# Moving the small per-sequence work to other positions of an eight-position attention loop, with part of it given to GpSimd, VectorE and a transpose form

**Trace summary.** The page is one execution under the profiler, slowest core; times in us unless marked ns, Lnnn a source line. Parts: engine busy times, 40 slices in busy tenths (PEclk is TensorE's granted clock), DMA queues, the critical chain, the costliest instruction groups (busy, mean ns, idle before and its releaser), DMA issues.

```text
span 1031.0 us, 33697 instructions
## 1 busy us (share of the span) xinstructions
PE 954.4 (93%) x12282; PEld 713.2 (69%) x12282; DVE 862.4 (84%) x2212; ACT 835.7 (81%) x2693; POOL 674.6 (65%) x767
## 2 busy tenths in 40 slices
PE   3679999999999999999999999999999999999997
PEld 1456776776777677676777777677677767767775
DVE  6787898889888888998888889888988988887752
ACT  2478979798797979879788897979879797988974
POOL 2175667767676676667677666676767667676765
PEclk8798999999999999999999999999999999999999
DMA  6000000000000000000000000000000000000000
GB/s 202 1 2 2 3 7 0 5 0 0 5 0 5 0 0 5 0 5 0 5 0 0 5 0 5 0 5 0 0 5 0 5 2 2 7 2 7 2 7 7
DMA packets 9503, 7.94 MB, mean 8 GB/s; under 512 B 1896, under 2 KB 8176, under 8 KB 9456
## 3 DMA queue, kind: packets, MB, share of 16 engines
q1 hardware_dynamic: 9024, 7.04, 2.1%
q10 hardware_dynamic: 432, 0.26, 0.2%
HBM read 5.20 MB, written 2.10 MB: 7 GB/s over the span
## 4 chain that ended last, share of the span: by engine, by line
PE 39%; DVE 22%; issue 15%; ACT 12%; POOL 10%; DVEq 1%; DMA 0%; POOLq 0%; ACTq 0%
PE ps_s L951 12%; PE ps_mv L840 12%; POOL prob L240 8%; ACT prob L389 8%; PE ps_mv L981 7%; PE ps_t L967 7%; DVE negmax L669 4%; ACT probT L397 3%; DVE g_e L640 3%; DVE q_m L656 2%; DVE v_m L661 1%; DVE h_tok L560 1%; DVE gsum L635 1%; POOL rms L224 1%; DVE x_n L506 1%
## 5 line engine op out<-in xcount | busy, mean ns | idle before, releaser
L240 POOL TENSOR_TENSOR prob<-prob,fac 128x512 f32<-128x512 f32 x512 | 516.3, 1040 | 211.3 <-DVE fac L682 210.0
L389 ACT ACTIVATE prob<-ps_s,negmax 128x256 f32<-128x256 f32 x1024 | 480.5, 489 | 89.5 <-DVE negmax L669 89.4
L669 DVE TENSOR_REDUCE negmax<-ps_s 128x2 f32<-128x512 f32 x512 | 329.2, 681 | 42.4 <-PE ps_s L951 41.8
L397 ACT ACTIVATE probT<-ps_t 128x1024 f32<-128x1024 f32 x256 | 270.0, 1055 | 61.4 <-PE ps_t L967 61.4
L951 PE MATMUL ps_s<-k_m,q_m 64*128 64x256 f32 x2048 | 282.5, 397 | 35.4 <-DVE o_m L688 18.0
L981 PE MATMUL ps_mv<-probT,v_m 128*64 128x256 f32 x2048 | 246.7, 381 | 0.5 <-DVE v_m L661 0.3
L951 PEld LDWEIGHTS ps_s<-k_m,q_m 64*128 64x128 f32 x2048 | 179.9, 188 | 94.4 <-issue 42.3
L389 ACT ACTIVATION_READ_ACCUMULATOR prob<-ps_s,negmax 128x1 f32 x1024 | 227.3, 222 | 0.0
L981 PEld LDWEIGHTS ps_mv<-probT,v_m 128*64 128x64 f32 x2048 | 150.1, 137 | 74.1 <-issue 7.5
L967 PEld LDWEIGHTS ps_t<-ident,prob 64*128 64x128 f32 x4096 | 158.5, 139 | 42.3 <-issue 36.7
L967 PE MATMUL ps_t<-ident,prob 64*128 64x64 f32 x4096 | 179.3, 226 | 2.0 <-ACT probT L397 2.0
(11 more groups left out here) (126 smaller groups left out, 815.0 us busy)
## 6 DMA issues: line engine op xcount, KB each, us to landing
out<-xs SPq DMA_DIRECT2D x16, 128.0 KB, 1.8
xs<-in_x SPq DMA_DIRECT2D x1, 640.0 KB, 9.4
q_w<-in_qW SPq DMA_DIRECT2D x1, 512.0 KB, 5.3
k_w<-in_kW SPq DMA_DIRECT2D x1, 512.0 KB, 6.2
v_w<-in_vW SPq DMA_DIRECT2D x1, 512.0 KB, 7.0
v_b<-in_vb SPq DMA_DIRECT2D x1, 512.0 KB, 7.8
o_w<-in_oW SPq DMA_DIRECT2D x1, 512.0 KB, 8.3
w_gates<-in_W ACTq DMA_DIRECT2D x1, 256.0 KB, 3.4
```

Of the source, the lines that this page charges most:

```text
L240: pool.tensor_tensor(pr, pr, bc(fac[:, u * 4 + 2 * h:u * 4 + 2 * h + 2], T), ALU.mult).then_inc(s["scaled_ready"], 1)
L389: act.activation(prob[u][:, c * T:(c + 1) * T], ps_s[r][:, c * T:(c + 1) * T], ACT.Exp, bias=negmax[:, u * 4 + c:u * 4 + c + 1], accum_out ...
L397: act.activation(dst, ps_tt[:, :].rearrange("p (o i q) -> p o i q", o=2, q=64), ACT.Copy).then_inc(s["pT_ready"], 1)
L669: dve.tensor_reduce(negmax[:, u * 4 + 2 * h:u * 4 + 2 * h + 2], ps_s[r][:, h * 512:(h + 1) * 512].rearrange("p (c k) -> p c k", c=2), AX.X ...
```

**Timings so far.**

| | before |
|---|---|
| median of 3 runs | 1032.94 us (1031.33 to 1033.92) |
| the profiled execution's own time, and its span | 1032.79 us, 1031.0 us |
| mean granted TensorE clock | 0.986 |
| PE busy | 954.4 us (93%) |
| DVE busy | 862.4 us (84%) |
| ACT busy | 835.7 us (81%) |
| POOL busy | 674.6 us (65%) |
| chain that ended last, by engine | PE 39%, DVE 22%, issue 15%, ACT 12%, POOL 10% |
| scaling of prob, POOL (L240) | x512, mean 1040 ns |
| exponentials, ACT (L389) | x1024, mean 489 ns |
| copy of k into SBUF, ACT (L382), 128x256 out of PSUM | x127, mean 497 ns |
| root of two numbers per partition, POOL (L224) | mean 698 ns |

**Computes.**

```python
# stage 1, on layernorm(x); x is (16, 256, 128)
i_pre, f_pre, o_pre, z = split(x @ W + b)
i_gate = 10 * tanh((i_pre + input_bias) / 10); f_gate = -softplus(f_pre)
def step((c, n, m), t):                      # over the 256 tokens
    m_next = maximum(f_t + m, i_t)
    i_s = exp(i_t - m_next); f_s = exp(f_t + m - m_next)
    c = f_s * c + i_s * tanh(z_t); n = f_s * n + i_s
    h = sigmoid(o_t) * (c / (n + 1e-6))
x = x + h / sqrt(mean(h**2) + 1e-8) * scale
# stage 2, on layernorm(x): 8 experts, 16 heads of width 8, the best 2 experts of each token
r = relu(layernorm(x @ rW1.T + rb1) * ln_g + ln_b); probs = softmax(r @ rW2.T + rb2)
gates = top-2 of probs, normalised
for e in experts:
    q, k, v = x @ qW[e].T + qb[e], ...       # by heads
    o = softmax(q @ k.T / sqrt(8)) @ v
    acc += (o @ oW[e].T + ob[e]) * gates[e]
x = x + acc
```

**Patch.** In the loop the following is different.

- The transpose of the recurrence's result (hid) moves from the end of position 7 to position 0 and one sequence later (q2 in place of q1), and takes the form of the other small ones: 64x64 transposes in two PSUM banks in place of products with the identity. ScalarE squares, sums and copies it after the first exponential of position 0.
- The transpose of x_n moves from position 0 to 6 and the forget and input gates' products from the end of position 0 to the end of 6; the output and z products go from position 1 to 2. ScalarE reads these products in the next position, behind its copy of rank 0, and no longer at the end of the same one.
- The router's hidden product goes from the end of position 2 to just ahead of the projections of position 2; VectorE adds its bias and takes its moments in position 2 in place of 3.
- VectorE's part of the recurrence moves: the first reciprocals from 1 and 2 to 7, 2, 3 and 4; the two scans, the stabilising step and the denominators all to 4 (from 3, 3, 4, 5) with the first two reciprocals of the denominators.
- GpSimd adds the epsilons ahead of its roots (VectorE did) and multiplies h with scale; VectorE's three steps of the residual become two.
- VectorE, not ScalarE, copies k into SBUF in positions 1, 3 and 7.

```diff
+            def root(dst, src, eps, out, ready, done, q):
+                pool.tensor_tensor(out[:, :], src, eps, ALU.add).then_inc(s[ready], 1)
+                pool.wait_ge(s[ready], q + 1)
+                pool.tensor_tensor(dst[:, :], out[:, :], mhalf[:, :], ALU.pow).then_inc(s[done], 1)
+            def rsqrt(dst, mv, out, given, ready, done, q):
+                pool.wait_ge(s[given], 2 * q + 2)
+                root(dst, tile2(mv[:, :])[:, :, 1], eps_var[:, :], out, ready, done, q)
+            def hidden_scaled(q):
+                pool.wait_ge(s["ssq_ready"], 2 * q + 2)
+                root(rms, ssq[:, :], eps_ms[:, :], ms, "ms_ready", "rms_ready", q)
+                pool.wait_ge(s["htok_ready"], q + 1)
+                pool.tensor_tensor(tile2(h_tok[:, :]), tile2(h_tok[:, :]), over_tiles(scale_bc[:, :]),
+                                   ALU.mult).then_inc(s["h3_ready"], 1)
 
...
                 if q2 is not None and p == 0:
-                    rsqrt(rms, ms, "ms_ready", "rms_ready", q2)
+                    hidden_scaled(q2)
                 if q2 is not None and p == 1:
-                    rsqrt(rs2, ve2, "ve2_ready", "rs2_ready", q2)
-                if q0 is not None and p == 2:
-                    rsqrt(rs1, ve1, "ve1_ready", "rs1_ready", q0)
+                    rsqrt(rs2, mv2, ve2, "mv2_ready", "ve2_ready", "rs2_ready", q2)
+                if q0 is not None and p == 4:
+                    rsqrt(rs1, mv1, ve1, "mv1_ready", "ve1_ready", "rs1_ready", q0)
                 if q2 is not None and p == 6:
 
                     pool.wait_ge(s["qk_ps"], n + 2)
                 if q2 is not None and p == 6:
                     tokens_in(q2)
                 if q2 is not None and p == 3:
-                    rsqrt(rs3, ve3, "ve3_ready", "rs3_ready", q2)
+                    rsqrt(rs3, mv3, ve3, "mv3_ready", "ve3_ready", "rs3_ready", q2)
                 if q1 is not None and p == 4:
                     input_times_z(q1)
                 if exists(n - 1):
                     scaled(n - 1, (p - 1) % PAIRS, 0)
                     scaled(n - 1, (p - 1) % PAIRS, 1)
...
-            def hidden_tokens(q, bank=ps_m):
+            def hidden_tokens(q, bank=None):
                 act.wait_ge(s["h_ps"], q + 1)
                 for j in range(2):
-                    act.activation(sq[:, j * 128:(j + 1) * 128], bank[:, j * 128:(j + 1) * 128], ACT.Square,
+                    src = from_halves()[:, :, j, :] if bank is None else tile2(bank[:, j * 128:(j + 1) * 128])
+                    act.activation(tile2(sq[:, j * 128:(j + 1) * 128]), src, ACT.Square,
                                    accum_out=ssq[:, j:j + 1]).then_inc(s["ssq_ready"], 1)
-                act.activation(h_tok[:, :], bank[:, 0:T], ACT.Copy).then_inc(s["htok_ready"], 1)
+                dst = row_halves(h_tok) if bank is None else h_tok[:, :]
+                src = from_halves() if bank is None else bank[:, 0:T]
+                act.activation(dst, src, ACT.Copy).then_inc(s["htok_ready"], 1)
...
                     to_sbuf(n - 3, (p - 3) % PAIRS, 0)
+                if q1 is not None and p == 2 and isinstance(b, int) and b == 0:
+                    forget_input(q1)
                 if q1 is not None and p == 2:
                     input_exp(q1)
+                if q1 is not None and p == 3:
+                    output_z(q1)
+                if q0 is not None and p == 7:
+                    forget_input(q0)
                 exp(n, p, 0, 0)
-                if q1 is not None and p == 0:
+                if q2 is not None and p == 0:
+                    hidden_tokens(q2)
+                if q1 is not None and p == 1 and isinstance(b, int) and b == 0:
                     normed_t(q1)
                 if q2 is not None and p == 2:
                     routed_t(q2)
                     router_hidden_t(q2)
                 if q2 is not None and p == 5:
                     choices_t(q2)
+                if q0 is not None and p == 6:
+                    normed_t(q0)
                 for c in range(1, 4):
                     exp(n, p, 0, c)
                 if exists(n - 3):
                     to_sbuf(n - 3, (p - 3) % PAIRS, 1)
                 exp(n, p, 1, 0)
-                if exists(n + 1):
+                if exists(n + 1) and p not in K_ON_DVE:
                     k_evac(n + 1, (p + 1) % PAIRS)
                 for c in range(1, 4):
                     exp(n, p, 1, c)
 
-                if q1 is not None and p == 0:
-                    forget_input(q1)
-                if q1 is not None and p == 1:
-                    output_z(q1)
                 if q2 is not None and p == 4:
                     gate_exp(q2)
-                if q1 is not None and p == 7:
-                    hidden_tokens(q1)
...
             choices_t(0, ps_v)
-            hidden_tokens(1, ps_t[0])
             for p in range(PAIRS):
                 cycle(0, p, 1, 2, 3)
             with act.Fori(1, B - 3) as b:
                 dst = expand[:, r * 128:(r + 1) * 128].rearrange("p (h e d) -> p h e d", h=2, e=NE)
                 dve.tensor_copy(dst, src.to_broadcast([128, 2, NE, DH])).then_inc(s["expand_ready"], 1)
 
-            def moments(st, mv, ve, src, n_stats, n_mv, n_ve, q):
+            def moments(st, mv, src, n_stats, n_mv, q):
                 for j in range(2):
                     dve.bn_stats(st[:, 6 * j:6 * j + 6], src[j]).then_inc(s[n_stats], 1)
                 dve.wait_ge(s[n_stats], 2 * q + 2)
                 dve.memset(fence[:, :], 0.0)
                 for j in range(2):
                     dve.bn_aggr(mv[:, 2 * j:2 * j + 2], st[:, 6 * j:6 * j + 6]).then_inc(s[n_mv], 1)
-                dve.wait_ge(s[n_mv], 2 * q + 2)
-                dve.tensor_scalar(ve[:, :], tile2(mv[:, :])[:, :, 1], 1e-5, None, ALU.add).then_inc(s[n_ve], 1)
 
...
+                dve.wait_ge(s["th_ready"], q + 1)
+                dve.tensor_scalar(e_f[:, :], e_f[:, :], 1.0, None, ALU.add).then_inc(s["sfa_ready"], 1)
+                dve.wait_ge(s["sfa_ready"], q + 1)
 
             def scans(q):
                 dve.wait_ge(s["sf_ready"], 4 * q + 4)
                 dve.tensor_tensor(hid[:, :], run_c[:, :], rdn[:, :], ALU.mult).then_inc(s["h_ready"], 1)
 
 
-            def mean_square(q):
-                dve.wait_ge(s["ssq_ready"], 2 * q + 2)
-                dve.tensor_scalar(ms[:, :], ssq[:, :], 1.0 / D, 1e-8, ALU.mult, ALU.add).then_inc(s["ms_ready"], 1)
-
             def residual(q):
-                dve.wait_ge(s["htok_ready"], q + 1)
+                dve.wait_ge(s["h3_ready"], q + 1)
                 dve.wait_ge(s["rms_ready"], q + 1)
                 for j in range(2):
-                    h_j = h_tok[:, j * D:(j + 1) * D]
-                    dve.scalar_tensor_tensor(h_j, h_j, rms[:, j:j + 1], scale_bc[:, :], ALU.mult,
-                                             ALU.mult).then_inc(s["h3_ready"], 1)
-                dve.wait_ge(s["h3_ready"], 2 * q + 2)
...
+            def k_evac(n, p):
+                dve.tensor_scalar(k_m[p % 2][:, :], ps_m[:, T:2 * T], SCALE, k_b[:, p:p + 1], ALU.mult,
+                                  ALU.add).then_inc(s["k_ready"], 1)
...
-                if q2 is not None and p == 3:
-                    router_hidden(q2)
                 if p == 5 and exists(n - PAIRS):
                     finished(b - 1)
                 if q2 is not None and p == 6:
                     masks(q2)
                 maxes(n, p, 0)
                 maxes(n, p, 1, (0,))
+                if q2 is not None and p == 2:
+                    router_hidden(q2)
                 if q2 is not None and p == 4:
                     logits(q2)
                 if exists(n + 1):
                     v_evac(n + 1, (p + 1) % PAIRS)
                 maxes(n, p, 1, (1,))
-                if q2 is not None and p == 0:
-                    mean_square(q2)
                 if exists(n + 1):
                     q_evac(n + 1, (p + 1) % PAIRS, b if p + 1 < PAIRS else b + 1)
-                if q1 is not None and p == 7:
-                    hidden(q1)
+                    if p in K_ON_DVE:
+                        k_evac(n + 1, (p + 1) % PAIRS)
                 if q2 is not None and p == 0:
                     residual(q2)
+                    moments_mid(q2)
                 if q2 is not None and p == 1:
                     normed_mid(q2)
-                if q0 is not None and p == 1:
-                    moments_in(q0)
-                if q1 is not None and p == 1:
-                    forget_chunks(q1, 0)
-                if q2 is not None and p == 3:
+                if q2 is not None and p == 2:
                     router_moments(q2)
                     router_weighted(q2)
-                if q1 is not None and p == 3:
-                    scans(q1)
+                if q1 is not None and p == 2:
+                    if isinstance(b, int) and b == 0:
+                        forget_add(q1)
+                        forget_chunk(q1, 0)
```

(161 more changed lines are left out.)

15 lines of the change are left out of this document (4 added, 11 removed).

**Estimate beforehand.** TensorE was taken to set the pace, busy 93% of the span. Gains of 1.8, added waits of 2.7 and 0.4 for k summed to +0.5 us per sequence, about +7 us over 14: 1039 us, range 1014 to 1058.

**After the run.** The edit cost 4.6% of the run time.

The changed kernel takes 1081.12 us (median of 4 runs, 1080.71 to 1081.72) against 1033.43 us of the kernel before in the same session (1031.33 to 1034.69): ratio 1.0464, 95% interval 1.0445 to 1.0483. It is 48 us slower, where +6 us had been forecast.

The account below looks back on a forecast made before the run.

Parts of the forecast that it names:

- The mechanism of the wait and its place: Position 5: TensorE waits longer for the residual xs, because VectorE works almost without a pause in position 4.
- The size of the wait: Position 5: TensorE's wait for xs, 0.38 us before, should grow by about 2.1 us per sequence.
- The new steps: VectorE, position 4: a reciprocal, two scans, denominators and two more reciprocals, overlapped some 3.0 us.
- the gate steps: VectorE, position 4: they seem held up by GpSimd's scaling and may shrink by 0.5 to 0.9 us.
- the sum, which put the clock at nothing: Whole sequence: -1.8 + 2.7 - 0.4 = +0.5 us, with no term for TensorE's clock.
- the gap of 1.09 us in position 4: TensorE idles behind VectorE, overloaded in position 3 by scans and router moments; expected to go.
- ScalarE's late copy: Position 0: TensorE's gap of 0.41 us behind this copy is expected to go, as ScalarE's work leaves position 7's end.
- TensorE's wait for h_tok: Position 0: TensorE waits for two squares and a copy by ScalarE instead of one copy, about 0.6 us more.
- the sum of gains less that wait: Per sequence: 1.8 us from gaps and the cheaper hid transpose, 0.4 from k waits, less 0.6 in position 0.
- smaller waits for k: Per sequence: a gain of 0.4 us entered in the sum.
- The strongest way to the other side: Position 4: TensorE's 4.2 us output projection absorbs VectorE's load, gate steps avoid GpSimd; about 1010 us; chance of faster 0.34.
- +0.5 had been forecast: Whole loop: net slowdown of 0.5 us per sequence, about +7 us over 14 sequences; chance of slower 0.55.

**Why the prediction was right about the way and wrong about the size.**

The main cause is that the change puts more of the recurrence on VectorE in position 4 (a sigmoid reciprocal, two scans, the denominators and two of their reciprocals), where VectorE already was the last to arrive. It reaches the residual xs 3.7 us later, TensorE waits 4.1 us for it in every sequence instead of 0.4, and then runs 4.9 us at a granted clock of 0.50. With these steps alone moved in the old kernel it took 1081.6 us (one run), as long as with the whole change (1081.1), against 1031.5 before. With the change kept but the scans, the stabilising step and the denominators back in their old positions it took 1044.8 us.

- The mechanism of the wait and its place were named: a wait for xs in position 5 behind an overfull VectorE in position 4. With 0.95 us of reciprocals taken out of that position the wait fell from 4.1 to 3.2 us and the time from 1081 to 1069 us.
- The size of the wait was too small: growth of 2.1 us forecast, 3.7 measured. The new steps had been put at 3.0 us and took 3.3 (between the choice of the experts and the factors 2.4 more, two reciprocals 0.9). The steps of that choice took 1.64 us in place of 0.93: the last three (diff and two goh) now run beside GpSimd's sum of the outputs and its product of input gate and z, and end when these end (diff 0.37 us in place of 0.14, goh 0.79 in place of 0.26). That comes from the rest of the change, by the rows: GpSimd now does an epsilon and a root, 0.9 us, ahead of these two in position 4. Where the recurrence alone was moved the two goh steps took 0.25 us and the wait was 3.6 us, 0.5 shorter. And the gate steps, said to shrink by 0.5 to 0.9 us, of which the forecast took the 0.9, shrank by 0.2 from the factors to their end. An idle of 0.39 us ahead of them went and the first no longer meets GpSimd's scaling (0.16 us in place of 0.75), but the last now does (0.96 in place of 0.17).
- A term was missing from the sum, which put the clock at nothing, and it is the largest single part of the miss (1.9 of 3.0 us per sequence; the longer wait is 1.6, position 6 adds 0.2, and the gains, 0.7 better than forecast, go the other way): after an idle of 4 us TensorE's clock falls to its lower level. With TensorE kept busy on spare products in the same wait the clock stayed at 1.00 and the two positions took 1.90 us less, though VectorE came just as late. That is, as an estimate, some 26 us of the 48 (1.90 us in 13.5 sequences, 48 us divided by 3.52 us per sequence). The clock had not fallen after the kernel's earlier gaps of 1.1 us, and the prediction had no row of a long one in the loop.
- The gains were somewhat larger than forecast: the gap of 1.09 us in position 4 and ScalarE's late copy went, position 0 got TensorE's wait for h_tok (0.66 us, 0.6 forecast), and the six positions outside 5 and 6 took 2.26 us less, where 1.6 had been the sum of gains less that wait. Of the 1.6, the 0.4 us for smaller waits for k stood on no row. The positions 7, 1, 2 and 3 together did take 0.57 us less, and TensorE's weight loads waited 6.4 us in all for ScalarE's copy of k in place of 29.7, but no run shows that the one comes from the other.
- Some of these gains may stand only beside the load they were bought with. With the scans and denominators back in their old positions the gap in position 4 returned, longer (1.54 us), the one in 5 was 1.02 us in place of 0.38, a new one of 0.81 us behind VectorE appeared in 6, and the kernel was 0.9 us per sequence, 13 us in all, slower than before. What the rest of the layout costs by itself that run does not show, since it leaves two sigmoid reciprocals in position 3 (1.0 us), which the old kernel did in 2, and a third reciprocal of the denominators in 5. The copy of k in position 3 (0.47 us) and the choice held up by GpSimd in 4 belong to the rest of the layout. Which of all these does it was not tried.
- The strongest way to the other side, that position 4 absorbs the load because TensorE's output projection lies there, fell: that projection (3.66 us, 4.2 with the bias product ahead of it) was already covered by VectorE's old list, since TensorE waited 0.38 us for xs behind it before. The 1010 us of that way also lay below the stated range of 1014 to 1058 us.

In numbers: 3.7 (wait) + 1.9 (clock) + 0.2 (position 6, where the transpose of x_n now stands: 6.72 us in place of 6.55 at the full clock) - 2.3 (elsewhere) is the measured 3.5 us per sequence; +0.5 had been forecast.

**What to carry to other kernels.**

Where engines run fixed lists in lockstep, ask of every position which engine comes last there, and add nothing to that engine in that position before its price is known; that another engine also has a long piece of work in it is no room if the list already covers it. Once an added wait makes an idle of several microseconds on TensorE, price the slow stretch behind it too. Short VectorE steps are to be costed by what GpSimd does at that moment. Moving them ahead of the instruction that sets GpSimd off can cost as much elsewhere: with the gate steps moved ahead of the factors TensorE's wait for xs fell from 4.1 to 1.3 us, but a wait of 2.3 us for the chain behind GpSimd came, and the kernel took 1078.4 us in place of 1081.1.

**What the runs showed of the hardware.**

- TensorE's granted clock was 0.50 to 0.51 (1.2 GHz) in the 3.2 to 5.8 us behind idles of 4.1, 3.3 and 3.1 us, and after 1.34 and 2.27 us with 1.3 us of work between. It was 0.58 over the 4.1 us behind an idle of 3.6 us. After 1.54, 1.09 and 1.08 us it stayed at 1.00 (2.4 GHz).
- VectorE's steps on 16 numbers per partition took 0.96 to 0.98 us while GpSimd ran its scalings of 1.04 us, each ending about when one of those ended, and 0.17 to 0.18 us when they ran ahead of them. The Trainium skill says in "SBUF — State Buffer", section "SBUF: two separate sides", that VectorE and GpSimd share a pair of ports as an exclusive lock, kept for a whole instruction, which a VectorE step with two SBUF inputs needs. By that rule these steps wait for the running scaling to end; the traces agree for these steps, which have two inputs in SBUF: 0.97 against 0.18 us.
- Adding 14 or 28 matmul instructions (with as many weight loads) to TensorE's loop body raised the instruction transfers from 31 to 130 or 131, about 8 per pass of the loop, and stopped TensorE 11 times, once between two passes, for 3.0 us (28 added) or 4.4 us (14 added) on average. The Trainium skill says in "Advanced Engine Details and Errata", section "ISA Cache", that TensorE has 128 KB for instructions in lines of 16 KB. By those figures it would hold 8 lines, an estimate; 2.15 MB in 131 transfers is 16 KB each. The runs agree with a loop body that no longer fits, without showing that this is the reason of the stop. No run here looked for the exact size.
